# First pass of a two-pass convolution block: where small VectorE operations read, how GpSimd's low parts are cut, and which engine copies stored y

## The edit

In the chain of 128 x 4 operations the deviation and the scale are each also written to PSUM, so that the square, the third coefficient and the centre take one input from PSUM; the wait in front of the centre goes. GpSimd's low part of a turned unit is made in two instructions, a tile each. The four tiles of y to be stored are copied from PSUM to y_sb by ScalarE (keep_y), and VectorE takes the statistics of this unit from y_sb; the banks are then released by these copies. One Gram block of the last row moves behind its low and high halves.

```diff
--- before.py
+++ after.py
@@ -22,7 +22,7 @@
 TURNED = (0, 3)
 DIRECT = (1, 2, 4)
 LO_DVE = 2
-BLOCKS_AT = (((0, 1), (1, 2), (1, 2)), ((1, 1), (1, 1), (3, 0)))
+BLOCKS_AT = (((0, 1), (1, 2), (1, 2)), ((1, 1), (1, 1), (2, 1)))
 
 
 def conv_block_kernel(nc, x, conv, gamma, beta, group_avg, out):
@@ -168,7 +168,7 @@
         ybar_ps = stat_ps[:, 0:CT * B].rearrange("p (t b) -> p t b", t=CT)
 
 
-        gm_ps, var_ps, t0_ps, t1_ps, t2_ps = [stat_ps[:, CT * i:CT * (i + 1)] for i in range(5)]
+        gm_ps, var_ps, t0_ps, t1_ps, t2_ps, dev_ps, scale_ps = [stat_ps[:, CT * i:CT * (i + 1)] for i in range(7)]
         moments_ps = stat_ps[:, 0:2 * CT].rearrange("p (a t) -> p a t", a=2)
 
 
@@ -410,8 +410,9 @@
 
             def deviations(image):
                 dve.wait_ge(means_ready, image + 1)
-                link(v.tensor_tensor(dev[:, :], x_mv[:, :, 0], gm_ps, ALU.subtract))
-                v.tensor_tensor(dev2[:, :], dev[:, :], dev[:, :], ALU.mult).then_inc(dev2_ready, 1)
+                v.tensor_tensor(dev[:, :], x_mv[:, :, 0], gm_ps, ALU.subtract)
+                link(v.tensor_tensor(dev_ps, x_mv[:, :, 0], gm_ps, ALU.subtract))
+                v.tensor_tensor(dev2[:, :], dev[:, :], dev_ps, ALU.mult).then_inc(dev2_ready, 1)
 
             def coefficients(image, h):
                 dve.wait_ge(std_ready, image + 1)
@@ -419,13 +420,12 @@
                 link(v.scalar_tensor_tensor(t0_ps, var_ps, GN_EPS, g_r[:, :], ALU.add, ALU.mult))
                 link(v.tensor_tensor(t1_ps, t0_ps, g_r[:, :], ALU.mult))
                 link(v.tensor_scalar(t2_ps, t1_ps, -0.5, 1.5, ALU.mult, ALU.add))
+                v.scalar_tensor_tensor(scale_ps, t2_ps, G_SCALE, g_r[:, :], ALU.mult, ALU.mult)
                 link(v.scalar_tensor_tensor(coef[:, h, 0, :], t2_ps, G_SCALE, g_r[:, :], ALU.mult, ALU.mult))
                 v.scalar_tensor_tensor(coef[:, h, 1, :], gm_ps, -1.0, coef[:, h, 0, :], ALU.mult, ALU.mult)
-                v.scalar_tensor_tensor(coef[:, h, 2, :], x_mv[:, :, 0], -1.0, coef[:, h, 0, :],
+                v.scalar_tensor_tensor(coef[:, h, 2, :], x_mv[:, :, 0], -1.0, scale_ps,
                                        ALU.mult, ALU.mult).then_inc(coef_ready, 1)
-                dve.wait_ge(coef_ready, image + 1)
-                v.tensor_tensor(centre[:, :, image], coef[:, h, 1, :], coef[:, h, 2, :],
-                                ALU.subtract).then_inc(centre_ready, 1)
+                v.tensor_tensor(centre[:, :, image], dev_ps, coef[:, h, 0, :], ALU.mult).then_inc(centre_ready, 1)
 
             def make_lo(j, h, u):
                 m = 2 * j + h
@@ -439,14 +439,13 @@
             def count_y(j, h, row):
                 m, d = 2 * j + h, row // CH
                 stored = d == DIRECTS - 1
-                if stored and row % CH == 0 and not begins(j, h):
-                    dve.wait_ge(y_out, 16 * m)
                 for place in range(2 * (row % CH), 2 * (row % CH) + 2):
                     ot, ps = ORDER[place], banks[place][:, 0:N]
-                    dve.wait_ge(y_done, TILES * m + CT * d + place + 1)
                     if stored:
-                        v.tensor_copy(y_sb[:, 0, ot, :], ps).then_inc(y_moved, 1)
-                    v.bn_stats(y_stats[:, h, ot, d, :], ps).then_inc(y_counted, 1)
+                        dve.wait_ge(y_moved, CT * m + place + 1)
+                    else:
+                        dve.wait_ge(y_done, TILES * m + CT * d + place + 1)
+                    v.bn_stats(y_stats[:, h, ot, d, :], y_sb[:, 0, ot, :] if stored else ps).then_inc(y_counted, 1)
 
             def y_moments(m, h):
                 dve.wait_ge(y_counted, TILES * (m + 1))
@@ -724,8 +723,11 @@
                 if u in TURNED and not (begins(j, h) and u == 0):
                     pool.wait_ge(lo_turned[1 - TURNED.index(u)], 16 * (m + TURNED.index(u)))
                 pool.wait_ge(hi_ready, UNITS * m + u + 1)
-                p.tensor_tensor(at[:, 1, LO_DVE:CT], xbuf[:, h, LO_DVE:, unit_cols(u)], at[:, 0, LO_DVE:CT],
-                                ALU.subtract).then_inc(lo1_ready, 1)
+                step = 1 if u in TURNED else CT - LO_DVE
+                for ct in range(LO_DVE, CT, step):
+                    last = p.tensor_tensor(at[:, 1, ct:ct + step], xbuf[:, h, ct:ct + step, unit_cols(u)],
+                                           at[:, 0, ct:ct + step], ALU.subtract)
+                last.then_inc(lo1_ready, 1)
 
             def sums(j, h, u):
                 m, d = 2 * j + h, DIRECT.index(u)
@@ -813,14 +815,27 @@
             def seed(j, h, row):
                 m, d, place = 2 * j + h, row // CH, 2 * (row % CH)
                 act.wait_ge(both_done, ROWS * m + row + 1)
-                if not (begins(j, h) and d == 0):
+                if d:
                     act.wait_ge(y_counted, TILES * m + CT * (d - 1) + place + 2)
+                elif not begins(j, h):
+                    act.wait_ge(y_moved, CT * (m - 1) + place + 2)
                 a.copy(banks[place + 1][:, 0:N], banks[place][:, 0:N]).then_inc(seeded, 1)
+
+            def keep_y(m, row):
+
+                for place in range(2 * (row % CH), 2 * (row % CH) + 2):
+                    act.wait_ge(y_done, TILES * m + CT * (DIRECTS - 1) + place + 1)
+                    if not (type(m) is int and m == 0) and place == 0:
+                        act.wait_ge(y_out, 16 * m)
+                        act.wait_ge(y_counted, TILES * m)
+                    a.copy(y_sb[:, 0, ORDER[place], :], banks[place][:, 0:N]).then_inc(y_moved, 1)
 
             def window(j, h, ahead=True):
                 j1, h1 = after(j, h)
 
                 sum_hi(j, h, 2)
+                if not begins(j, h):
+                    keep_y(2 * j + h - 1, ROWS - 1)
                 normalise(j, h, 3)
                 seed(j, h, 1)
                 make_hi(j, h, 3)
@@ -853,8 +868,12 @@
 
                 if ahead:
                     normalise(j1, h1, 2)
+                keep_y(2 * j + h, ROWS - 2)
+                if ahead:
                     seed(j1, h1, 0)
                     make_hi(j1, h1, 2)
+                else:
+                    keep_y(2 * j + h, ROWS - 1)
 
             def prepare2():
                 act.wait_ge(coef_saved, B)
@@ -1028,8 +1047,10 @@
                 m, d, place = 2 * j + h, row // CH, 2 * (row % CH)
                 if row % CH == 0:
                     pe.wait_ge(sum_lo_ready, DIRECTS * m + d + 1)
-                if not (begins(j, h) and d == 0):
+                if d:
                     pe.wait_ge(y_counted, TILES * m + CT * (d - 1) + place + 1)
+                elif not begins(j, h):
+                    pe.wait_ge(y_moved, CT * (m - 1) + place + 1)
                 form_half(banks[place][:, 0:N], d_split[d], "both", row % CH).then_inc(both_done, 1)
 
             def low_and_high(j, h, row):
```

## The computation

```python
# x: (32, 512, 56, 56) f32; conv holds 1023 taps; gamma, beta: 512 each
def layer(x, conv, gamma, beta):
    g = group_norm(x, G=32, eps=1e-5)              # 16 channels x 56 x 56 per group and image
    kernel = conv[:, 0, 0][arange(512)[None, :] + arange(512)[:, None]]   # Hankel matrix
    y = einsum('bchw,oc->bohw', g, kernel)         # 1x1 convolution
    mean, var = y.mean((0, 2, 3)), y.var((0, 2, 3))    # over all 32 images
    return x + relu((y - mean) * rsqrt(var + 1e-5) * gamma + beta)
```

## Baseline

| | |
|---|---|
| median of 3 runs | 2919.51 us (2918.46 to 2920.14) |
| profiled execution, its own time | 2918.52 us |
| its span | 2916.6 us |
| busy share PE, DVE, ACT, POOL | 94%, 90%, 80%, 57% |

### Its profile

How to read it: one execution, slowest core, us unless ns; L and a number is a source line. 1 busy time by engine, 2 the same in 40 slices (tenths; PEclk the granted TensorE clock), 3 DMA queues, 4 the chain that set the end, 5 groups by cost and what they waited for, 6 DMA issues and landing times.

```text
span 2916.6 us, 47796 instructions
## 1 busy us (share of the span) xinstructions
PE 2743.2 (94%) x15044; PEld 1478.5 (51%) x15044; DVE 2620.0 (90%) x4292; ACT 2337.1 (80%) x2850; POOL 1660.6 (57%) x740
## 2 busy tenths in 40 slices
PE   2999999999999999999998999999999999999999
PEld 0555555555555555555554555555555555555554
DVE  7888888888888888888857999999999999999998
ACT  4767667766667667676665999999999999999998
POOL 3566565655656565655663555555555555555554
PEclk9999999999999999999999999999999999999999
DMA  7999889898988889888992999999999999999996
GB/s 264 254 243 238 228 225 244 237 239 224 248 239 229 230 223 248 239 241 216 251 235 96 313 338 319 323 341 333 318 327 340 331 319 327 338 332 316 331 340 215
DMA packets 794621, 794.39 MB, mean 272 GB/s; under 512 B 474704, under 2 KB 753360, under 8 KB 794576
## 3 DMA queue, kind: packets, MB, share of 16 engines
q1 hardware_dynamic: 794576, 793.84, 88.3%
HBM read 441.45 MB, written 234.88 MB: 232 GB/s over the span
## 4 chain that ended last, share of the span: by engine, by line
PE 41%; POOL 23%; issue 22%; DVE 9%; ACT 3%; DMA 1%; SPq 1%; DVEq 0%; POOLq 0%; ACTq 0%
PE g_ps L1006 22%; POOL arena L766 12%; POOL arena L763 11%; PE y_ps L992 6%; PE y_ps L994 6%; PE y_ps L993 6%; DVE x_stats L391 2%; DVE y_stats L449 2%; DVE arena L436 1%; DVE y_sb L467 1%; DMA arena<-arena 1%; ACT arena L879 1%; DVE y_sb L448 1%; DMA xbuf<-x 0%; DVE y_mv L455 0%
## 5 line engine op out<-in xcount | busy, mean ns | idle before, releaser
L1006 PE MATMUL g_ps<-arena 128*128 128x256 f16 (+2 forms) x4480 | 770.7, 324 | 1.2 <-DMA arena<-arena 1.1
L766 POOL TENSOR_TENSOR arena<-arena 128x896 f16<-128x896 f32 x192 | 417.7, 2175 | 581.1 <-DVE arena L644 581.1
L727 POOL TENSOR_TENSOR arena<-xbuf,arena 128x896 f16<-128x896 f32 (+1 forms) x160 | 467.9, 2924 | 438.6 <-ACT arena L806 425.9
L1006 PEld LDWEIGHTS g_ps<-arena 128*128 128x128 f16 x4480 | 443.5, 99 | 331.1 <-issue 22.5
L992 PE MATMUL y_ps<-arena,d_hi 128*128 128x448 f16 x1536 | 542.9, 353 | 0.0
L993 PE MATMUL y_ps<-arena,d_hi 128*128 128x448 f16 x1536 | 542.6, 353 | 0.0
L994 PE MATMUL y_ps<-arena,d_lo 128*128 128x448 f16 x1536 | 542.5, 353 | 0.0
L791 ACT ACTIVATE xbuf<-xbuf,coef 128x448 f32<-128x448 f32 (+1 forms) x640 | 529.8, 899 | 0.0
L391 DVE BATCH_NORM_STATS2 x_stats<-xbuf 128x6 f32<-128x448 f32 x896 | 488.2, 609 | 7.3 <-DMA xbuf<-x 7.3
L436 DVE TENSOR_TENSOR arena<-xbuf,arena 128x896 f16<-128x896 f32 (+1 forms) x160 | 318.6, 1992 | 67.1 <-ACT arena L806 60.5
L763 POOL TENSOR_TENSOR arena<-arena 128x896 f16<-128x896 f32 x192 | 362.8, 1890 | 22.0 <-ACT arena L893 22.0
(11 more groups left out here) (118 smaller groups left out, 4963.7 us busy)
## 6 DMA issues: line engine op xcount, KB each, us to landing
xbuf<-x SPq DMA_DIRECT2D x320, 896.0 KB, 6.8
out<-xbuf SPq DMA_DIRECT2D x224, 896.0 KB, 5.1
xbuf<-x SPq DMA_DIRECT2D x64, 1792.0 KB, 7.7
y_scratch<-y_sb SPq DMA_DIRECT2D x32, 896.0 KB, 7.7
y_sb<-y_scratch SPq DMA_DIRECT2D x32, 896.0 KB, 6.7
arena<-arena SPq DMA_TRANSPOSE x128, 10.0
arena<-conv SPq DMA_DIRECT2D x1, 511.5 KB, 9.8
hankel<-conv SPq DMA_DIRECT2D x1, 448.0 KB, 10.4
```

What stands on the lines that cost most here:

```text
L727: p.tensor_tensor(at[:, 1, LO_DVE:CT], xbuf[:, h, LO_DVE:, unit_cols(u)], at[:, 0, LO_DVE:CT], ALU.subtract).then_inc(lo1_ready, 1)
L766: p.tensor_tensor(split[:, r % SPLITS, 1, CH:CT], g2[:, r % 2, CH:], split[:, r % SPLITS, 0, CH:CT], ALU.subtract).then_inc(lo3_ready, 1)
L1006: return t.matmul(out, left, right, start=start, stop=False, skip_group_check=True)
```

## Expected

The prediction took TensorE to bound the first pass, with 75 us of waits for VectorE's y statistics. Winning 75 to 85% of these, about 58 us, gave 2919.5 - 58 = 2861 us, range 2840 to 2898.

## Measured

The edit saved 0.95% of the run time.

The changed kernel takes 2891.48 us (2890.81 to 2893.6), the kernel before 2919.72 us beside it: ratio 0.9905, 95% interval 0.9888 to 0.9922. It is 28 us faster, just under half of the 58 us forecast. The second pass stays as it was (its last 1280 us hold the same 6582 matmuls, busy 1250.4 us, before and after); the difference lies in the first.

A forecast was written before the change was run, and what follows sets the result against it.

The forecast's parts named there:

- The bound: First pass: TensorE sets the time; idle almost wholly ahead of the first matmul of "both" halves, 75.1 us for VectorE's y statistics.
- The mechanism of the chain: VectorE's square, both inputs in SBUF, takes up to 3.55 us beside GpSimd; about 0.17 us with an input in PSUM.
- The sum: First pass: 75 us of TensorE waits, 75 to 85% taken as won, about 58 us.
- 2.8 us of chain: VectorE, per image: 1.6 + 0.7 + 0.8 from square, third coefficient and centre, less 0.3 for two extra small operations.
- 2.5 us of copies: VectorE, per image: its four copies of stored y go, which stood ahead of the statistics freeing a bank at the image's end.
- the term for ScalarE's lateness: Image's end: ScalarE must wait for the last row before normalising, some 2 us of lateness, given back in its later waits.
- all small waits for ScalarE and the DMA: First pass: the rest of TensorE's 75 us of waits, kept after taking 75 to 85% as won.
- strongest way to a slower kernel: ScalarE's last-row waits delay normalise, GpSimd and transposes; TensorE waits 3 us more an image than saved, near 2945 us; slower 0.07.

## Looking back

### Why the direction was right and the gain half of the forecast

**The main cause.** The change wins because its chain of small operations no longer has two inputs in SBUF, and it gives 46 of these 72 us back, mainly because ScalarE now copies stored y. With the chain alone the kernel took 2844.91 us, ratio 0.9751, a gain of 72 us; with the chain and ScalarE's copies 2895.75 us, ratio 0.9920; with GpSimd's split added 2897.85 us, ratio 0.9933; and with the moved Gram block, the whole change, 2891.48 us, ratio 0.9905. So the copies cost some 50 us while the Gram block stays in its place, the split nothing that can be measured, and the moved block gave back at most a few (6 us, with intervals that overlap). But the moved block turned about half of the copies' loss into another one. In the whole change TensorE waits 25 us for copies and transposes (53 with the block in its place, 1.5 with the chain alone), and the wait for the Gram sum, described below, adds 9 us of waits for statistics and 18 us of clock not granted. That is 51 us more than with the chain alone by the traces, and 46 were measured. The moved block without ScalarE's copies was not run, so what it costs by itself stays open.

**The bound was read right, its price too low.** The forecast said that TensorE sets the first pass and loses time only in front of the "both" matmuls (those that open the bank of each row), where it waits for VectorE's statistics, 75 us in all, and that no more could be won. The place was right. But the granted clock (the share of TensorE's full clock that it was given) was left out, so the ceiling was some 109 us and not 75: behind each idle time of 3.94 us, once in two images, TensorE ran at 0.50 of its clock for some microseconds, 34.1 us of clock not granted from 140 to 1500 us. With the chain alone the longest wait is 0.74 us and this is 1.0 us. By the Trainium skill (TensorE: Matmul & The Clock Gate, What's actually happening) the array has two clocks, 1.2 and 2.4 GHz, and falls back to the lower after idling; the 0.50 right behind the idle times agrees.

**The mechanism of the chain was right.** The forecast said that the square of the deviations is long because both its inputs lie in SBUF and GpSimd works beside it, and that y statistics which TensorE waits for stand behind it. It took 0.16 or 3.55 us, the long one behind a GpSimd instruction that began 0.04 us before it (858.33 and 858.37 us) and ended just before it. The forecast did not see that the short ones stand beside the same GpSimd instruction, but begin just ahead of it: the order of starts decided, 14 long and 15 short. With one input in PSUM it took 0.157 to 0.158 us every time, GpSimd begun before it or not. By the Trainium skill (SBUF — State Buffer, Who interferes with whom) a VectorE instruction with two SBUF inputs contends with a GpSimd instruction that reads SBUF, and one with a single SBUF input, outside the modes that use both ports, does not; both timelines agree.

**The sum treated freed VectorE time as won wherever it lay.** The forecast added 2.8 us of chain and 2.5 us of copies an image and took 75 to 85% of TensorE's 75 us of waits as won. VectorE's work fell by even more, 177 us over the pass, but TensorE's waits for statistics, copies and transposes fell by 12 us only, from 76.2 to 64.4; the rest of the gain is 15 us of clock. The 2.5 us of copies taken from VectorE bought nothing in its statistics: with ScalarE's copies added to the chain, TensorE waited for VectorE's statistics 17.3 us in 800 us, with the chain alone 18.3 us. A bank's release needs either VectorE's copy and statistics or ScalarE's copy, and the second is shorter only if ScalarE comes at once.

**The step that failed is the term for ScalarE's lateness.** The forecast put it at some 2 us an image, given back in later waits, and the sum kept only 17 of the 75 us for all small waits for ScalarE and the DMA. With the chain and ScalarE's copies, the normalise at the image's end starts 4.4 us behind the work before it, in every image, where it started at once before the change and with the chain alone; in the whole change it is 2.8 us. Not all of this is given back before TensorE needs the result. ScalarE's order is fixed: the copy of row 4 stands behind a normalise of 2.71 us and frees its bank late (TensorE waits 0.86 us), and the copies of the last row wait 2.82 + 0.60 us for TensorE with the next unit's normalise, high parts and transposes behind them (TensorE waits 0.64 us for the transpose). TensorE's waits for copies and transposes are 27 us in 800 us, and with them its waits rise by 48 us over the kernel, close to the 50 that the copies cost. The waits for transposes go with the lateness: 12.4 us in 800 us at 4.4 us, and 8.3 us at 2.8 us, in the changed kernel without its Gram sum.

The forecast had named this chain of lateness as its strongest way to a slower kernel, and gave 3 us an image "more than it saves", near 2945 us. By these words the sum would be 2919.5 + 31 x 3, over 3000 us; 2945 fits 3 us an image of new waits less some 2.3 saved. Measured were 1.5 us an image of new waits, half of that price, and they took most of the gain but not all.

**A new wait that the forecast didn't see.** The moved Gram block ends later, and once in two images VectorE sums the Gram matrix, after waiting 2.03 us for that block, ahead of the statistics that free TensorE's bank: TensorE waits 2.76 us there and in most pairs runs at the lower clock behind it (18.9 us not granted). With the sum merely placed behind the last row's statistics the changed kernel took 2863.71 us, ratio 0.9816, 28 us less: the wait fell to 1.70 us and the slow stretches went. With the sum left out but for the last pair (a kernel whose batch variance is wrong) it took 2853.62 us. With the block put back the long wait went too, but each image's waits for the copies and transposes grew, and the kernel took 2897.85 us.

**The account closes.** A pair of images takes 93.6 us before (mean of 12), of which 5.2 are waits and 2.4 clock not granted: 85.9 left. The chain alone: 88.3, waits 2.0: 86.2 left. The whole change: 91.5, waits 4.2, clock 1.4: 85.9 left. With the chain and ScalarE's copies: 91.4, waits 5.0: 86.4 left. So waits and clock together explain each time to within 0.5 us a pair.

### What to carry to other kernels

Before adding up an engine's freed time, list the waits of the bounding engine one by one over one period: here three quarters of them were one wait of 3.94 us once in two images, with one cause. Price each idle time of TensorE with the granted clock of the stretch behind it. Moving work to a less busy engine puts it into that engine's fixed order: ask what stands ahead of it when TensorE needs the result, and what stands behind it while it waits for TensorE.

### What the runs showed of the hardware

- Idle times of 3.94 us were each followed by the lower clock; those of 2.76 us by a slow stretch in most pairs but not all (none behind 344, 894 and 1351 us); where the longest wait of each pair was 1.70 us, with the Gram sum behind the last statistics, the pairs showed none, and from 140 to 1500 us 1.7 us of clock were not granted in all.
- A shorter wait can be worth more than its length: 1.06 us less a pair took 15 us of waits off (and put 7 us of others in their place), but with 17 us of clock given back it gave 28 us.
- A VectorE instruction of 128 x 4 elements with both inputs in SBUF took 3.55 us each of the 14 times that it began about 0.04 us behind a GpSimd instruction of 3.58 us, and 0.16 us each of the 15 times that it began 0.04 to 0.14 us ahead of it; with one input in PSUM it took 0.16 us in either order (28 times behind, once ahead).
- Copies of 128 x 448 from PSUM took 0.53 us on ScalarE and 0.62 us on VectorE (medians of 128).
